# Output bias inside TensorE's sums, variance by aggregation, and GpSimd's work in another order

## The edit

Four things are changed together. The output bias no longer goes through GpSimd: at the start it is split into three bf16 terms on three partitions, and TensorE adds the three rows by one bf16 matmul against ones ahead of each output projection. The variance and mean come from one aggregation per 128 tokens in place of six small operations over both halves of the statistics, with the epsilon as the bias of ScalarE's square root; the statistics of each half of the residual follow that half. GpSimd forms the low part of x right after z, ahead of the sums of the taps. The scatters of a batch go in groups of 8, 5, 2 and 1, not 8, 7, 1, and the first group waits for only the rows that it reads. The destination numbers are written by one operation, not two.

```diff
-GROUPS = (range(8), range(8, 15), range(15, TT * TOPK))
+TERMS = 3
+GROUPS = (range(8), range(8, 13), range(13, 15), range(15, TT * TOPK))
...
-            def add_bias(i):
-                pool.wait_ge(ld_xtok, 16 * (i + 1))
-                nc.gpsimd.tensor_tensor(out=xtok[:, :, :], in0=xtok[:, :, :],
-                                        in1=bout[:, :].unsqueeze(1).broadcast_to([P, TT, D]),
-                                        op=ALU.add).then_inc(pool_xb, 1)
...
             def body(i, q, h):                      # GpSimd
+                if two_next(i):
+                    round_x(i + 2)
                 if third:
                     pool.wait_ge(pe_x1T, DC * i)
+                    if not (isinstance(i, int) and i >= B):
+                        pool.wait_ge(act_row, TT * (i - 1))
                     scatters(i - 2, q, groups_of(i - 2)[1])
...
-                if two_next(i):
-                    round_x(i + 2)
                 if has_next(i):
                     pool.wait_ge(dve_z, DC * (i + 2))
-                if not is0(i) and has_this(i):
-                    add_bias(i)
+                if two_next(i):
+                    rest_x(i + 2)
                 if third and has_this(i):
                     scatters(i - 2, q, groups_of(i - 2)[2])
...
-                if two_next(i):
-                    if is0(i):
-                        pool.wait_ge(ln_nmr, 1)
-                    else:
-                        pool.wait_ge(dve_row, 3 * i)
-                    rest_x(i + 2)
+                if third and has_this(i):
+                    scatters(i - 2, q, groups_of(i - 2)[3])
                 if not is0(i):
                     pool.wait_ge(dve_slot, SLOT_N * i)
-                    pool.wait_ge(dve_row, 3 * i)
+                    pool.wait_ge(dve_row, ROW_N * i)
                     if not (isinstance(i, int) and i >= B - 1):
-                        pool.wait_ge(act_row, TT * i)
+                        pool.wait_ge(act_row, TT * i - 2)
                     scatters(i - 1, 1 - q, groups_of(i - 1)[0])
...
             def project_out(i):
                 pe_e.wait_ge(dve_y, DC * (i + 1))
                 for t in range(TT):
+                    te_.matmul(bank[4 + t // 2][:, (t % 2) * D:(t % 2 + 1) * D], ones_mask[0:TERMS, :], bias_rows[:, :],
+                               start=True, stop=False)
                     for c in range(DC):
                         mm = te_.matmul(bank[4 + t // 2][:, (t % 2) * D:(t % 2 + 1) * D],
                                         yx[:, c, t * P:(t + 1) * P], w_out[:, c, :],
-                                        start=(c == 0), stop=(c == DC - 1))
+                                        start=False, stop=(c == DC - 1))
...
             pe_e.wait_ge(ld_out, 32)
+            pe_e.wait_ge(bias_split, BIAS_SPLIT)    # ahead of the first batch
...
                 if has_this(i):                     # ScalarE
-                    act.wait_ge(ln_var, i + 1)
-                    sc.activation(sd[:, :], var[:, :], ACT.Sqrt).then_inc(ln_sd, 1)
+                    act.wait_ge(ln_mv, TT * (i + 1))
+                    sc.activation(sd[:, :], mv[:, :, 1], ACT.Sqrt, bias=eps[:, :]).then_inc(ln_sd, 1)
...
             def norm_var(n):
-                even, odd = stats[:, :, 0:3], stats[:, :, 3:6]
-                dve.wait_ge(ln_bn, TT * (n + 1))
-                ve.tensor_tensor(mdiff[:, :], even[:, :, 1], odd[:, :, 1], ALU.subtract).then_inc(ln_mv, 1)
-                ve.tensor_tensor(msum[:, :], even[:, :, 1], odd[:, :, 1], ALU.add).then_inc(ln_mv, 1)
-                ve.tensor_tensor(var[:, :], even[:, :, 2], odd[:, :, 2], ALU.add).then_inc(ln_mv, 1)
-                dve.wait_ge(ln_mv, 5 * n + 1)
-                ve.tensor_tensor(mdiff[:, :], mdiff[:, :], mdiff[:, :], ALU.mult).then_inc(ln_mv, 1)
-                dve.wait_ge(ln_mv, 5 * n + 3)
-                ve.tensor_scalar(var[:, :], var[:, :], 1.0 / D, EPS, ALU.mult, ALU.add).then_inc(ln_mv, 1)
-                dve.wait_ge(ln_mv, 5 * (n + 1))
-                ve.scalar_tensor_tensor(var[:, :], mdiff[:, :], 0.25, var[:, :], ALU.mult, ALU.add).then_inc(ln_var, 1)
+                for t in range(TT):
+                    dve.wait_ge(ln_bn, TT * n + t + 1)
+                    ve.bn_aggr(out=mv[:, t, :], in_=stats[:, t, :]).then_inc(ln_mv, 1)
...
+            def split_bias():                       # VectorE, once
+                dve.wait_ge(ld_out, 32)
+                dve.wait_ge(ld_ident, 16)
+                steps = 0
+                for n in range(TERMS):
+                    whole = (bout, *bias_rest)[n]
+                    after(dve, bias_split, steps)
+                    ve.tensor_copy(bias_part[:, n, :], whole).then_inc(bias_split, 1)
+                    steps += 1
+                    if n < TERMS - 1:
+                        dve.wait_ge(bias_split, steps)
+                        ve.tensor_tensor(bias_rest[n], whole, bias_part[:, n, :], ALU.subtract).then_inc(bias_split, 1)
+                        steps += 1
+                dve.wait_ge(bias_split, steps)
+                ve.tensor_scalar(bias_rows[:, :], bias_part[:, 0, :], ident[0:TERMS, 0:1], None, ALU.mult).then_inc(bias_split, 1)
+                for n in range(1, TERMS):
+                    steps += 1
+                    dve.wait_ge(bias_split, steps)
+                    ve.scalar_tensor_tensor(bias_rows[:, :], bias_part[:, n, :], ident[0:TERMS, n:n + 1], bias_rows[:, :],
+                                            ALU.mult, ALU.add).then_inc(bias_split, 1)
...
             def residual(i):
-                dve.wait_ge(pool_xb, i + 1)
+                dve.wait_ge(ld_xtok, 16 * (i + 1))
                 for a in range(2):
                     dve.wait_ge(pe_o, 2 * i + a + 1)
                     ve.tensor_tensor(r[:, 2 * a:2 * a + 2, :].rearrange("p t d -> p (t d)"), bank[4 + a][:, :],
                                      xtok[:, 2 * a:2 * a + 2, :].rearrange("p t d -> p (t d)"), ALU.add).then_inc(dve_r, 1)
-                dve.wait_ge(dve_r, 2 * (i + 1))
-                for t in range(TT):
-                    norm_stats(r, t)
+                    dve.wait_ge(dve_r, 2 * i + a + 1)
+                    for t in range(2 * a, 2 * a + 2):
+                        norm_stats(r, t)
                 norm_var(i)
```

More of the change, by code:

```diff
@@ L164, in build @@
         fpar = sb("fpar", [HF, 4])
-        bout = sb("bout", [P, D])
+        bias_rows = sb("bias_rows", [TERMS, D], BF16)
+        eps = sb("eps", [P, 1])
         ident = sb("ident", [P, P])
@@ L185, in build @@
         var = sb("var", [P, TT])
-        mdiff = sb("mdiff", [P, TT])
-        msum = sb("msum", [P, TT])
+        mv = sb("mv", [P, TT, 2])
+        mean = mv[:, :, 0]
         sd = sb("sd", [P, TT])
@@ L233, in build @@
         tab_col = [sb(f"tab_col{g}", [P, 2], I32) for g in range(2)]
-        tab_row = bout[0:1, 0:NTILE].bitcast(I32)
+        tab_row = sb("tab_row", [1, NTILE], I32)
         tab_e = sb("tab_e", [1, 2 * AT_Y + NTILE + 2 * UNROLL], I32)
@@ L269, in build @@
             Y = ab_("Y", [P, 2, 2, 2 * D])
+            bout, *bias_rest = (Y[0:TERMS, 0, n // 2, n % 2 * D:(n % 2 + 1) * D] for n in range(TERMS))
+            bias_part = Y[0:TERMS, 1, 0, :].bitcast(BF16).rearrange("p (n d) -> p n d", d=D)
             mats = ab_("mats", [P, TT + 2, L])
@@ L306, in build @@
         ld_xtok = sem("ld_xtok")
-        ln_bn, ln_mv, ln_var, ln_sd, ln_rstd, ln_nmr = (
-            sem(n) for n in ("ln_bn", "ln_mv", "ln_var", "ln_sd", "ln_rstd", "ln_nmr"))
+        ln_bn, ln_mv, ln_sd, ln_rstd, ln_nmr, sum_var = (
+            sem(n) for n in ("ln_bn", "ln_mv", "ln_sd", "ln_rstd", "ln_nmr", "sum_var"))
+        bias_split = sem("bias_split")
         k_mm, k_arg, k_sin, k_filt, k_fwd, k_even, k_sum, zeroed = (
@@ L318, in build @@
                              "dve_r", "dve_acc", "dve_slot", "dve_row"))
-        pool_xb, pool_conv, pool_seen, dve_seen = (sem(n) for n in ("pool_xb", "pool_conv", "pool_seen", "dve_seen"))
+        pool_conv, pool_seen, dve_seen = (sem(n) for n in ("pool_conv", "pool_seen", "dve_seen"))
         act_tap = sem("act_tap")
@@ L334, in build @@
         f_add, f_root, f_ob, end_stored = (sem(n) for n in ("f_add", "f_root", "f_ob", "end_stored"))
-        end_mv, end_var, end_root, end_rstd, end_nmr = (sem(n) for n in ("end_mv", "end_var", "end_root", "end_rstd", "end_nmr"))
+        end_mv, end_root, end_rstd, end_nmr = (sem(n) for n in ("end_mv", "end_root", "end_rstd", "end_nmr"))
         drain_sd, drain_rstd = sem("drain_sd"), sem("drain_rstd")
@@ L338, in build @@
         pe_sum, act_sum = sem("pe_sum"), sem("act_sum")
-        ARG_N, TOP_N, SLOT_N, YN = 7, 2 * TT + 4, 4, 6
+        ARG_N, TOP_N, SLOT_N, YN, ROW_N = 7, 2 * TT + 4, 4, 6, 2
         TAB_AT = ((0, 3, 7, 11), (17, 21, 25, 29))
-        ZEROED = 9 + UC
+        ZEROED = 10 + UC
+        BIAS_SPLIT = 8
         BATCH_ROWS = 16 * TT * TOPK
@@ L488, in _ @@
```

(35 more changed lines are left out.)

## What the kernel has to compute

```python
u = x @ W_in + b_in                        # 256 -> 768
uc = short_conv(u, short_w, short_b)       # 3 taps along the sequence
x0, x1, v = split(uc, 3)
z = causal_fft_conv(v * x1, filter, filter_bias)
x = layernorm(x + (z * x0) @ W_out + b_out)
probs = softmax(x @ gate.T); top_w, top_idx = top_k(probs, 4)
moe = sum over the 4 experts of top_w * ((silu(x @ w1) * (x @ w3)) @ w2)
out = layernorm(x + moe + shared_expert(x))
```

## Baseline

| | |
|---|---|
| median of 3 runs | 595.08 us (594.03 to 599.25) |
| profiled execution, its own time | 597.64 us |
| its span in the profile | 595.8 us |
| busy TensorE | 517.7 us (87%) |
| busy VectorE | 484.0 us (81%) |
| busy ScalarE | 373.5 us (63%) |
| busy GpSimd | 376.9 us (63%) |

### One profiled run, no edit

How to read it: one execution, slowest core, us unless ns; L and a number is a source line. 1 busy time by engine, 2 the same in 40 slices (tenths; PEclk the granted TensorE clock), 3 DMA queues, 4 the chain that set the end, 5 groups by cost and what they waited for, 6 DMA issues and landing times. The chain is left out here.

```text
span 595.8 us, 11114 instructions
## 1 busy us (share of the span) xinstructions
PE 517.7 (87%) x3164; PEld 450.8 (76%) x3165; DVE 484.0 (81%) x1067; ACT 373.5 (63%) x769; POOL 376.9 (63%) x337
## 2 busy tenths in 40 slices
PE   5997998989899898998894589999999998988654
PEld 2786877867687676877664389999999998988643
DVE  5879699999999999999887966555554888877854
ACT  4635485856748567485615536777777777876652
POOL 0261305886778877788574877777676677767740
PEclk9898998989989899898876889999999999999977
DMA  7549121472333323322873886666667999989975
GB/s 246 164 115 378 39 70 36 156 235 98 126 99 133 116 95 126 97 97 80 285 254 125 247 261 178 208 194 189 191 195 229 309 318 363 309 298 345 361 257 206
DMA packets 72119, 116.58 MB, mean 196 GB/s; under 512 B 10006, under 2 KB 54103, under 8 KB 71770
## 3 DMA queue, kind: packets, MB, share of 16 engines
q1 hardware_dynamic: 42858, 61.86, 33.5%
q0 software_dynamic: 21136, 45.76, 22.2%
q10 hardware_dynamic: 8080, 8.41, 4.0%
HBM read 72.35 MB, written 47.87 MB: 202 GB/s over the span
## 5 line engine op out<-in xcount | busy, mean ns | idle before, releaser
L744 POOL DMA_INDIRECT token_parts<-ty,goes x144 | 143.7, 998 | 59.0 <-issue 30.8
L718 POOL DMA_INDIRECT expert_rows<-row,slot x112 | 131.1, 1171 | 44.3 <-issue 31.9
L992 PE MATMUL bank<-w_hi,xtT_hi 128*128 x288 | 87.8, 305 | 8.3 <-DVE xtT_lo L1735 8.3
L993 PE MATMUL bank<-w_lo,xtT_hi 128*128 x288 | 81.7, 284 | 0.0
L994 PE MATMUL bank<-w_hi,xtT_lo 128*128 x288 | 81.4, 283 | 0.0
L992 PEld LDWEIGHTS bank<-w_hi,xtT_hi 128*128 128x128 f32 x288 | 54.8, 190 | 8.6 <-issue 8.6
L1269 ACT ACTIVATE ty<-bank,xt 128x256 f32<-128x256 f32 x144 | 60.3, 471 | 0.1
L775 PE MATMUL bank<-zt,mats 128*128 128x256 f32 x256 | 57.6, 383 | 0.0
L1735 DVE TENSOR_TENSOR xtT_lo<-bank,xtT_hi 128x512 fp32r<-128x512 f32 x72 | 49.4, 687 | 9.0 <-ACT xtT_hi L1258 8.4
L993 PEld LDWEIGHTS bank<-w_lo,xtT_hi 128*128 128x128 f32 x288 | 55.1, 191 | 0.0
L994 PEld LDWEIGHTS bank<-w_hi,xtT_lo 128*128 128x128 f32 x288 | 55.1, 191 | 0.0
(11 more groups left out here) (212 smaller groups left out, 1418.3 us busy)
## 6 DMA issues: line engine op xcount, KB each, us to landing
xt<-expert_rows SPq DMA_DIRECT2D x144, 129.0 KB, 2.4
row<-token_parts SPq DMA_DIRECT2D x21, 640.0 KB, 6.5
row_last<-token_parts SPq DMA_DIRECT2D x7, 640.0 KB
xT<-in_xT SPq DMA_DIRECT2D x8, 512.0 KB, 3.8
xtok<-in_x SPq DMA_DIRECT2D x8, 512.0 KB, 3.4
w_hi<-in_w POOLq DMA_DIRECT2D x1, 4096.0 KB, 16.4
w_lo<-in_w SPq DMA_DIRECT2D x4, 1024.0 KB, 10.5
xT_hi<-in_xT POOLq DMA_DIRECT2D x7, 512.0 KB, 4.5
```

Source lines behind the costliest of these rows:

```text
L718: pool.indirect_dma_start(out=rows_d, out_offset=bass.IndirectOffsetOnAxis(ap=slot[q][:, n:n + 1], axis=0), in_=src[:, n // TOPK, n % TOPK ...
L744: pool.indirect_dma_start(out=parts_d, out_offset=bass.IndirectOffsetOnAxis(ap=goes[:, q_ * UNROLL + u:q_ * UNROLL + u + 1].bitcast(U32), ...
L992: te_.matmul(ps, x_hi, w_hi, start=first, stop=False)
L993: te_.matmul(ps, x_hi, w_lo, start=False, stop=False)
```

## A guess before measuring

The prediction took VectorE to bound the batches, and summed 595 - 13 (batches) + 2.5 (start) - 1 (closing normalization) = 583.5, forecasting 584 us, range 577 to 592.

## On the chip

New time over old: 1.0251, so slower.

| | before | changed |
|---|---|---|
| median | 597.26 us (594.03 to 599.94, 10 runs) | 612.50 us (607.84 to 616.46, 10 runs) |
| profiled execution, its own time | 597.64 us | 613.39 us |
| span in the profile | 595.8 us | 611.6 us |
| busy VectorE | 484.0 us (81%) | 460.7 us (75%) |
| busy GpSimd | 376.9 us (63%) | 362.7 us (59%) |

The ratio is 1.0251, with an interval of 1.0215 to 1.0286: slower by 2.5%, where 584 us was forecast. VectorE did lose 23 us of work.

What follows compares the result with a forecast made beforehand.

Steps and rivals of the forecast that it cites:

- VectorE's work bounds the batches of the kernel before: Middle of the run: VectorE works without a gap through the 37.3 us batch period, TensorE having only small waits.
- it falls by about 5 us in each: VectorE per batch: compare and product lose GpSimd waits of 2.6 and 1.2 us, aggregations save 1.4 us.
- the batches gain 2.2 us each, 13 us over six: Attention half: of VectorE's 5 us, 2.2 us shortens each batch, given TensorE's waits, bias matmuls, projection and last scatter.
- VectorE's row writes are where this would show: Batches: the last scatter runs behind the convolution's sums, and VectorE's row writes wait until it has landed.
- strongest way to the other side: Late lone scatter holds VectorE's row writes 3 us in six batches; with bias split about 602 us; slower given 0.05.
- the start pays about 2.5 us for the split of the bias: Start: splitting the bias into three rows, which the first forward transform awaits, costs about 2.5 us.
- four bias matmuls take TensorE about 0.4 us a batch: TensorE in each batch: its waits add up to some 3.5 us, and four bias matmuls take back about 0.4 us.
- the closing part gives back about 1 us: End of the kernel: the closing normalization gives back about 1 us; the expert half is otherwise unchanged and starts earlier.

## Looking back

### Why the prediction was wrong

**The main cause.** Two places in the order of work, not the work itself, made the kernel 2.5% slower. The changed kernel took 612.5 us. With the sixteenth scatter of each batch put back ahead of the convolution's sums it took 594.4 us, with TensorE's wait for the bias rows moved to the first output projection 603.7 us, and with both 583.7 us, 2.2% under the kernel before. The bias matmuls, the aggregations, the early low part of x and the earlier first group of scatters are all in that last kernel; how much of its gain each of them brings, no run separates.

The forecast added three terms: 13 us less in the batches, 2.5 us more at the start, 1 us less at the close. In the two profiles, with the first and the seventh sum of the shared expert as marks, they are 1.0 us more, 11.4 us more and 3.4 us more, together the 15.8 us between the spans (595.8 and 611.6). That the kernel with both orders put back comes to 583.7 us, where 584 was forecast, is partly chance: there the three terms are 16.7 us less, 1.4 more and 2.4 more.

**That VectorE's work bounds the batches of the kernel before, and that it falls by about 5 us in each: right.** It fell by 5.3 us on the three operations named: the one-hot compare from 2.98 to 0.39 us, the product from 2.27 to 1.22, the variance from 2.05 to 0.36 (in the order in which they were forecast: 2.6, 1.2 and 1.4 us less). The Trainium skill, "SBUF — State Buffer", section "Who interferes with whom", says that a VectorE operation on two tensors in SBUF contends with a GpSimd operation that reads SBUF. The trace agrees: the compare and the product, which read two such tensors each, lost the extra time once GpSimd's bias add and low part of x no longer ran beside them.

**That the batches gain 2.2 us each, 13 us over six: this step failed.** From the first to the seventh sum of the shared expert the kernel before takes 231.4 us, the changed one 232.4 us. The prediction saw that the last scatter now runs behind the sums and that VectorE's row writes wait for its landing, but gave that wait no price of its own: it counted 2.2 of the 5 us as gained. The wait took all of it. The scatter starts at 222.58 and lands at 225.05; the row buffer, of which there is one, is refilled by ScalarE only then; and ScalarE's copy of the next transform's even half stands behind that refill in its queue. VectorE waits 1.47 us for the landing and 2.33 us for the copy, and GpSimd's next scatter waits 4.38 us for the refilled rows. With the scatter ahead of the sums, the landing and the refill of the rows that the next scatters read pass while GpSimd adds, and the first and the seventh sum of the shared expert come 215.1 us apart, 16.4 us less than in the kernel before. So the gain was there, larger than forecast, and the order of one scatter took 17.3 us back (13.9 us by the two kernels in which the wait for the bias rows is late).

**That VectorE's row writes are where this would show: half right.** The prediction's strongest way to the other side was this scatter, landing late, with VectorE standing for 3 us before its row writes and a time of about 602 us. The cause was right, and so was its price, 2.9 us a batch (17.3 over six); the path was not, its total fell short mainly at the start, and the prediction gave a slower kernel a chance of only 0.05. The larger wait goes through ScalarE's queue, and behind it through GpSimd's own cycle: when the even half was copied ahead of the refill, VectorE's second wait went, but the kernel still took 604.7 us, with GpSimd at a period of 35.7 us, idle for 4.40 us of landing and refill and otherwise only for the 0.15 to 0.31 us around scatters.

**That the start pays about 2.5 us for the split of the bias: mis-sized.** No row stood behind the 2.5 us. By the first sum of the shared expert the kernel is 11.4 us late (111.81 against 100.39). The split takes 4.3 us on VectorE (36.40 to 40.68), and it stands behind the fold of the filter and a 1.28 us copy. TensorE's first transform of a batch, which had run beside these, waits for it: 40.89 in place of 33.32. Then it runs at a lower rate. In the stretch from 32 to 42 us the granted clock is 0.71 where it was 1.00, and the first 16 matmuls of the transform take 6.40 us against 3.62 for as many just before the wait. Read more finely, it is 1.00 up to 36 us, 0.50 (the lower level, 1.2 GHz) from 38 to 44 us, and 1.00 again from 47.3. From 66 to 82 us, behind another wait of TensorE of 3.56 us, the granted clock is 0.79, and three of the four pieces of the first output projection take 2.1 us each where one at the full 2.4 GHz takes 1.1. With only the wait moved to the projection, both stretches have a granted clock of 1.00 and the first sum comes at 100.26, although all of the split is still done. The kernel took 8.8 us less by that alone, and 10.7 us less where the scatter had been put back already. The Trainium skill, "TensorE: Matmul & The Clock Gate", section "What's actually happening", says that the throttled clock is the default and activity releases it; the trace agrees, with the lower clock setting in during the 6.93 us in which TensorE did nothing, and the full one back while it was working again.

These are windows of the two profiles (us from the start; busy time of TensorE, its weight loads, VectorE, ScalarE and GpSimd with their counts, granted clock, share of the DMA, GB/s). The changed kernel:

```profile
32.00:42.00 10.00, 3.07 (x13) 2.34 (x12) 6.44 (x11) 0.58 (x1) 7.17 (x5) 0.71 0.37 90
66.00:82.00 16.00, 13.16 (x46) 9.21 (x47) 7.63 (x20) 3.12 (x5) 6.99 (x5) 0.79 0.11 32
```

The same windows with only the wait for the bias rows moved to the first projection:

```profile
32.00:42.00 10.00, 10.00 (x47) 8.69 (x47) 8.20 (x15) 1.74 (x4) 5.61 (x4) 1.00 0.61 154
66.00:82.00 16.00, 16.00 (x78) 13.70 (x77) 13.56 (x25) 9.54 (x17) 1.41 (x2) 1.00 0.11 33
```

**That four bias matmuls take TensorE about 0.4 us a batch: low.** Each holds back the next matmul by 0.21 us (213.87 to 214.08 in one batch), 0.84 us for four. They did not undo the gain: with both orders put back the period is 33.8 us (203.63 to 237.39), against 37.2 before. But VectorE stands 0.97 us there for the second half of the projection, a wait that the kernel before does not have in the same batch, and whether the bias matmuls make part of it was not tested.

**That the closing part gives back about 1 us: not seen.** From the seventh sum to the end the kernel before takes 264.0 us and the changed one 267.4, and it is 266.4 to 268.2 us in the four other kernels run. None of them isolates this difference of about 3 us, so its cause stays open.

### What to carry to other kernels

When work is moved to the back of an in-order queue, follow what its completion releases: here one scatter of 1 us held the only row buffer, and the queue behind the refill, so that GpSimd stood for 4.4 us or more in every batch. A value that is needed late should be waited for late: the same wait, placed ahead of the first matmul that uses the bias and not ahead of an earlier transform, gave back 8.8 us. And a saving on the busiest engine is worth what the other cycles leave of it, so the cycle of each shared buffer (last reader, landing, refill, next reader) has to be added up like an engine's work.

### What the runs showed of the hardware that was not expected

The wait of TensorE for the bias rows at the start cost more than itself: 7.57 us of later start became 10.35 us at the first fold of V, because the transform behind it ran at the lower clock. In the kernel with only the scatter put back, the same 32 matmuls took 9.78 us, against 7.07 where TensorE had not stood still.

GpSimd's reading operations had held even VectorE's smallest ones: the subtraction of 4 elements per partition took 0.73 us beside GpSimd's sums in the kernel before, and 0.17 us in an earlier batch in which GpSimd stood still. Four aggregations take 0.36 us beside the same sums. What is held moves with the order: with the scatter back ahead of the sums, a product of the one-hot rows (256 elements per partition) runs beside GpSimd's sums and takes 1.17 us, where it took 0.42 in the kernel before, so part of the saving is lost again there.

One scatter's landing is not a constant: 2.44 to 2.54 us from its start in three batches of the changed kernel, but 6.70 us in a later one, where VectorE waited 3.27 us for it, as the chain of waits (start, duration, what) shows; the cause stays open:

```profile
293.94 6.70 DMA expert_rows<-row,slot
```
